# Issuing every second load of the gated activations from ScalarE's queue instead of GpSimd's

**Trace summary.** The page is one execution under the profiler, slowest core; times in us unless marked ns, Lnnn a source line. Parts: engine busy times, 40 slices in busy tenths (PEclk is TensorE's granted clock), DMA queues, the critical chain, the costliest instruction groups (busy, mean ns, idle before and its releaser), DMA issues.

```text
span 5900.8 us, 65260 instructions; the slowest of 8 cores (5856.0 to 5900.8 us)
## 1 busy us (share of the span) xinstructions
PE 4937.7 (84%) x27328; PEld 2520.9 (43%) x27328; DVE 710.4 (12%) x1027; ACT 1369.6 (23%) x1514; POOL 212.5 (4%) x283
## 2 busy tenths in 40 slices
PE   3999988997998899678999979999978777676761
PEld 3862242224223222433444434444436666565651
DVE  0211112112111211200000100000100000000011
ACT  0026636663663566100000000000000000000012
POOL 0000010001000000100000000000000000000000
PEclk9999999998999999899999989999998888888886
DMA  8110032006002300633223233223237978788883
GB/s 136 30 33 1 1 62 81 1 1 143 1 1 49 95 1 1 142 59 67 49 59 65 43 72 65 49 59 65 43 82 213 253 208 234 204 234 209 223 269 134
DMA packets 261614, 550.58 MB, mean 93 GB/s; under 512 B 48848, under 2 KB 145104, under 8 KB 241616
## 3 DMA queue, kind: packets, MB, share of 16 engines
q0 software_dynamic: 53104, 294.67, 23.6%
q1 hardware_dynamic: 160352, 186.71, 10.7%
q10 hardware_dynamic: 47872, 65.03, 3.5%
HBM read 608.21 MB, written 90.18 MB: 118 GB/s over the span
## 4 chain that ended last, share of the span: by engine, by line
PE 64%; DMA 20%; SPq 7%; ACT 3%; another core or an unknown queue 2%; DVE 2%; issue 2%; ACTq 1%; POOL 0%; DVEq 0%; POOLq 0%
PE stB L672 12%; PE stA L663 10%; DMA RB<-gat_hbm 9%; PE sr L431 9%; PE ho L423 8%; SPq L701 7%; PE stA L469 5%; PE stB L469 4%; PE sr L800 3%; DMA gat_hbm<-RE 3%; PE ho L800 3%; DMA RC<-r_hbm 3%; DMA RC<-wo_h 2%; PE stA L353 2%; PE stB L353 2%
## 5 line engine op out<-in xcount | busy, mean ns | idle before, releaser
L672 PE MATMUL stB<-RB,RC 128*128 128x512 bf16 x4096 | 929.9, 380 | 97.9 <-DVE RE L691 97.9
L663 PE MATMUL stA<-RB,RD 128*128 128x512 bf16 x4096 | 929.4, 380 | 48.2 <-ACT RE L682 29.2
L672 PEld LDWEIGHTS stB<-RB,RC 128*128 128x128 bf16 x4096 | 399.7, 98 | 591.2 <-issue 117.3
L663 PEld LDWEIGHTS stA<-RB,RD 128*128 128x128 bf16 x4096 | 398.9, 98 | 527.3 <-issue 53.3
L486 ACT ACTIVATE PTB<-stA 128x1024 bf16<-128x1024 f32 x512 | 524.7, 1025 | 408.8 <-PE stA L469 408.7
L423 PE MATMUL ho<-PTB,RE 128*128 128x512 bf16 x2048 | 614.0, 381 | 0.0
L431 PE MATMUL sr<-PTB,ONE 128*1 128x512 bf16 x2048 | 609.0, 379 | 0.0
L486 ACT ACTIVATE PTB<-stB 128x1024 bf16<-128x1024 f32 x512 | 524.2, 1024 | 185.5 <-PE stB L469 185.5
L682 ACT ACTIVATE RE<-stA 128x512 f32<-128x512 f32 x256 | 152.8, 597 | 1714.2 <-PE stA L663 1432.6
L800 PE MATMUL ho<-RA,RB 128*128 128x256 bf16 x2816 | 340.5, 287 | 173.7 <-DMA RB<-gat_hbm 153.1
L800 PE MATMUL sr<-RA,RB 128*128 128x256 bf16 x2688 | 318.8, 284 | 118.8 <-DMA RB<-gat_hbm 107.0
(11 more groups left out here) (80 smaller groups left out, 2264.8 us busy)
## 6 DMA issues: line engine op xcount, KB each, us to landing
RB<-gat_hbm POOLq DMA_DIRECT2D x28, 4096.0 KB, 21.8
RC<-wo_h POOLq DMA_DIRECT2D x32, 1024.0 KB, 9.9
RD<-wg_h POOLq DMA_DIRECT2D x32, 1024.0 KB, 9.0
RC<-wu_h POOLq DMA_DIRECT2D x32, 1024.0 KB, 14.1
gat_hbm<-RE SPq DMA_DIRECT2D x256, 128.0 KB, 13.0
RA<-wd_h POOLq DMA_DIRECT2D x8, 4096.0 KB, 45.5
RC<-xt_h POOLq DMA_DIRECT2D x16, 1024.0 KB, 8.7
RA<-xn_h POOLq DMA_DIRECT2D x128, 128.0 KB, 4.8
```

Of the source, the lines that this page charges most:

```text
L663: (lambda i=i, j=j, g=g, tc=tc, gb_off=gb_off: (lambda e: e.matmul(stA[:, gb_off:gb_off + 512], wg_ap(g % 2, i * 256 + j * 128, i * 256 + ...
L672: (lambda i=i, j=j, g=g, tc=tc, gb_off=gb_off: (lambda e: e.matmul(stB[:, gb_off:gb_off + 512], wu_ap(g % 2, i * 256 + j * 128, i * 256 + ...
```

**Starting point.**

| what | value |
|---|---|
| time, median of 2 runs | 5998.13 us (5972.25 to 6024.02) |
| the profiled execution's own time | 5902.35 us |
| its span, slowest core | 5900.8 us (cores 5856.0 to 5900.8) |
| TensorE matmul busy | 4937.7 us, 84% |
| ScalarE busy | 1369.6 us, 23% |
| VectorE busy | 710.4 us, 12% |
| chain that ended last: TensorE | 64% |
| chain that ended last: DMA | 20%, of which `RB<-gat_hbm` 9% of the span |
| loads `RB<-gat_hbm` by GpSimd | x28, 4096 KB, median 21.8 us to landing |

**Reference program.**

```python
def attn(x):                       # Wq 2048x2048, Wk and Wv 2048x128, Wo 2048x2048
    Q = (x @ Wq).reshape(b, s, 16, 128); K = x @ Wk; V = x @ Wv
    scores = jnp.einsum('bshd,btd->bhst', Q, K) / np.sqrt(128)
    head_out = jnp.einsum('bhst,btd->bshd', softmax(scores), V)
    return head_out.reshape(b, s, 2048) @ Wo

def ffn(x):                        # w_gate, w_up 8192x2048, w_down 2048x8192
    gate = jnp.einsum('bsd,hd->bsh', x, w_gate)
    up = jnp.einsum('bsd,hd->bsh', x, w_up)
    return jnp.einsum('bsh,dh->bsd', silu(gate) * up, w_down)

x = layernorm(x + attn(x))
x = layernorm(x + ffn(x))
```

**Change tried.** The odd-numbered loads of the activations are issued by ScalarE. The waits ahead of the load are the same and go to ScalarE too, and both stand at the same place of the program.

```diff
         if not reuse:
             gl = len(gat_loads)
             par_g = gl % 2
-            gq = "sync" if par_g == 0 else "gpsimd"
+            gq = "sync" if par_g == 0 else "scalar"
             if gl < 2:
                 r.w(gq, "d_gw0", 16 * 8 * 16)
                 r.w(gq, "d_gw1", 16 * 8 * 16)
                 r.w(gq, "sD1_g", 32)
             else:
                 r.w(gq, "s_down", (pos_g - 1) * 2)
             r.do(gq,
                 (lambda tc2=tc2, par_g=par_g: (lambda e: e.dma_start(
...
```

**Estimate beforehand.** Phase phD2 was taken as bound by load, block, then next load into each activation-buffer half. 640 us for 28 odd loads, less 90 for weights, plus 30 in the last pass, gave 580 us more: 6580 us, range 6390 to 6780.

**Outcome.** Change in run time: +9.9%.

With the odd-numbered loads on ScalarE's queue the kernel is slower: the ratio of the times is 1.0988, with a 95% interval of 1.0853 to 1.1123. The profiled execution takes 6494.29 us, against 5902.35 before. In some executions of every kernel here some cores show a lower granted clock for part of the time and take longer; such cores are left out of all comparisons, and where no execution was without them, the spans or the length of the stage on the other cores are used.

The account below looks back on a forecast made before the run.

Parts of the forecast that it names:

- The main cause: the odd load starts too late, because ScalarE's program order puts it behind the block before: In phD2, the odd load waits behind the preceding block's store, starting about 1.3 us after TensorE runs dry; about 640 us.
- The even load leaves at the same moment, so that both travel together; estimated 29 us, a pair 61 us: In phD2, the same block releases both loads; together 20.92 to 41.8 us, estimated 29; a pair takes 23 us more.
- The weight load can go a pass ahead, worth 90 us: In phD2, the 45.39 us weight load no longer stands behind GpSimd's activation loads, saving some 15 us in six passes.
- The odd loads of the last pass behind the normalisation, 30 us: In phD2's last pass, three odd loads come behind ScalarE's normalisation, 14.45 us per tile, estimated at 10 us more each.
- GpSimd's 2.76 us of issue are worth little: In phD2, the change takes away GpSimd's 2.76 us of issue, which was called little.
- The way to the other side, 5910 us: In phD2, odd loads still come early from ScalarE, saving six weight waits, near 5910 us; chance 0.03 for within 2%.

**Why the prediction was right.**

The change was forecast to make the kernel slower by 580 us, to 6580 us (6390 to 6780). The profiled executions differ by 591.9 us, and the ratio is 1.0988 (1.0853 to 1.1123), where 6580 over 5998 is 1.097. The mechanism was right. That the sum came so close is in part luck: two of its terms were wrong by some 80 and 55 us in opposite directions.

**The main cause: the odd load starts too late, because ScalarE's program order puts it behind the block before.** This held. In the change ScalarE issues the load 1.1 us after the preceding block has ended, and TensorE then waits 32 to 33 us for it. With the load one block earlier in the same engine's stream, on the same queue, the first seven passes of the down projection fell from 1712 to between 1233 and 1255 us (1165 before). With all loads on SyncE the late wait alone moved them from between 1189 and 1232 to between 1471 and 1485 us. The wait for the block two places back, which the diff carries over unchanged, no longer decides anything: the instructions that stand ahead of it do.

**The even load leaves at the same moment, so that both travel together; estimated 29 us, a pair 61 us.** This held, and it is a third or more of the loss: 160 to 209 us of the 547 in the seven passes came back with the even load held back until the odd one had landed, and some 235 us is the difference between the change and all loads, as late, in one queue. Measured are 31 us and 61 to 64 us a pair. With the even load held back the odd load took 17 us, a pair 51.4 us, and the kernel 6294 us. The Trainium skill ("DMA: Bandwidth & Descriptors", section "Issuing engines are not separate DMA queues") says that transfers of all issuing engines run on the same 16 transfer engines and interleave, and the section "Queues, rings and completion order" that each engine takes turns between its queues, packet by packet. The traces agree: 17 us alone, 31 us beside the other in a second queue, and 19.7 us in front of it in one queue.

**The weight load can go a pass ahead, worth 90 us.** This step failed. TensorE's waits for the weights themselves did vanish, but they were only 31.7 us in all, and the weights' transfer time is not free. Before, TensorE waited another 83 us for three even loads that travelled beside weights. After, it waits some 84 us for three such even loads (one of them took 41.65 us), and some 37 us more for three odd loads that meet weights (one took 45.47 us instead of 31). So the weights cost some 115 us before and some 120 us after, and nothing was saved. With the odd loads early in ScalarE's stream, letting the weights leave a pass ahead even cost some 35 us of the seven passes (1233 to 1255 us, against 1197 to 1221 with the weights no sooner than before). What did lower the sum is that four of the 25 odd loads of these passes travelled alone, at 17 us and not 31, because no even load is due beside the last load of every second pass: 4 x 14 = 56 us. With that in place of the 90 us, and with 62.6 us for a pair (the mean of the 15 that met neither weights nor a lone load) against 37.7 before, the seven passes come to 25 x (62.6 - 37.7) - 56 = 566 us more; the profiled cores show 560 (1170.4 to 1730.8), and the forecast's share for them was some 480.

**The odd loads of the last pass behind the normalisation, 30 us.** Right in kind, too large in size: the sum also held 23 us for each of this pass's three odd loads, so some 100 us for the pass in all. It is 44.7 us longer in the profiled cores (276.5 to 321.2 us between the first and the last of VectorE's additions), since three loads of 18.7 us and the first half of a block now stand in ScalarE's chain of statistics. Early loads on ScalarE don't cure this: the pass still took some 35 us more than before.

**GpSimd's 2.76 us of issue are worth little.** Right: the chain of the kernel before holds two of them, 2.74 and 2.75 us. With the same loads on SyncE, without the late wait, the kernel took 5949 us, no less than before.

**The way to the other side, 5910 us.** It needed an odd load that still came early from ScalarE's stream. The trace shows that it doesn't: it leaves 1.1 us after the block before has ended. Even with the odd loads early, on ScalarE or on SyncE, no run came in below the kernel before (5949 us at the least, against 5902).

**What to carry to other kernels.**

A transfer's issue takes a place in its engine's program order, and every wait ahead of it there becomes its own. Before a load is moved to an engine that also stores or computes results, read what stands ahead of it, and move it up in the program so that it is issued as soon as its buffer comes free. Where two loads must leave together and one is needed first, put them into one queue with the needed one in front: here that brought a pair from 62 to 51 us. And when a transfer is to go ahead, ask beside which other one it will then travel: the weights gained nothing by leaving earlier.

**What the runs showed of the hardware that was not expected.**

- A load of 4096 KB took 17.05 us alone and 31 us beside a second of the same size in another queue, and from the first issue to the last landing the two took 32.1 us, only 1.9 times as long as one. In front of the second in the same queue it took 19.7 us, and the one behind still came in time for the next block. So in one queue the load that was needed first came 11 us sooner than in two.
- With a mean granted clock of 0.73 over the stage 8192 matmuls were busy for 964.55 us, and with 0.84 for 976.78 us, so the lower mean didn't lengthen them. The rows of the changed kernel show the first 64 matmuls after a 32.52 us wait at 8.56 us and the next 64 at 6.99 us, so that wait cost about 1.6 us at its end. Fewer and longer waits would then explain the 12.2 us less, but no run tests this.
- GpSimd's queue was not the slow one. With the odd loads on SyncE or, early, on ScalarE, passes 1 to 7 took 1189 to 1255 us, and 1146 to 1172 us with GpSimd. In most of these runs the weights left earlier too; with the weights no sooner than before, and the odd loads early on ScalarE, it was 1197 to 1221 us.
